# Attention heads and their sums kept raw in device memory, with parts of queries and keys laid out row by row

### What is the reference?

```python
B, S, D = x.shape                      # 2, 1024, 256; HEADS = 16, HEAD_DIM = 16
qkv = jnp.einsum('bsd,ed->bse', x, Wqkv)
q, k, v = jnp.split(qkv, 3, axis=-1)   # each reshaped to (B, S, HEADS, HEAD_DIM)
logits = jnp.einsum('bihd,bjhd->bhij', q, k) * scale + pos_bias[None]
attn = jax.nn.softmax(logits, axis=-1)
out = jnp.einsum('bhij,bjhd->bihd', attn, v).reshape(B, S, D)
return jnp.einsum('bsd,ed->bse', out, Wout)
...
x = x + _L0_attn_ref(_layernorm(x, axis=-1), ...)
x = x + _L0_xattn_ref(_layernorm(x, axis=-1), ctx_768, ...)
x = x + _L0_ffn_ref(_layernorm(x, axis=-1), ...)
```

### What was edited?

Each finished unit is copied to one of four buffers and stored as it is, transposed, in device memory; a block of ones behind the values gives the sums sixteen times over. The transposes and reciprocals in the steps and the second transposes go. In the last three steps, which VectorE and SyncE now run unrolled, the sums are loaded in four batches, inverted, stored and spread over rows, and the heads are loaded and multiplied by them. The output projection is made in two halves, one for each 128 rows of heads, the last head passing through device memory at the end. The parts of queries and keys lie in device memory with the three parts of a row behind one another, and the load patterns are regrouped. Cut to its core:

```diff
-        o_all = sb("o_all", [P, NT, (H + 1) * DH])
+        heads_f = sb("heads_f", [P, CC * TOK + D])
...
-        o_sb = sb("o_sb", [P, 2, D])
+        o_sb = sb("o_sb", [P, UNITS, D])
...
-        d_q = nc.dram_tensor("d_q", (3, H * DH, TOK), BF16, kind="Internal").ap()
-        d_k = nc.dram_tensor("d_k", (3, H * DH, TOK), BF16, kind="Internal").ap()
+        d_q = nc.dram_tensor("d_q", (H * DH, 3, TOK), BF16, kind="Internal").ap()
+        d_k = nc.dram_tensor("d_k", (H * DH, 3, TOK), BF16, kind="Internal").ap()
...
+        d_ho = nc.dram_tensor("d_ho", ((H + 1) * 2 * DH, TOK), F32, kind="Internal").ap()
+        d_inv = nc.dram_tensor("d_inv", (H, TOK), F32, kind="Internal").ap()
+        d_rec = nc.dram_tensor("d_rec", (B, 2 * DH, S), F32, kind="Internal").ap()
...
-        plan = [("oT", 0), ("oT", 1), ("wo", 0), ("oT", 2), ("norm2", 0), ("wo", 1), ("oT", 3), ("wo", 2), ("norm2T", 0),
-                ("norm2", 1), ("wo", 3), ("norm2T", 1)]
-        extras = {4: [("norm2", 2)], 6: [("norm2T", 2)], 7: [("norm2", 3)], 8: [("norm2T", 3), ("norm3", 0)],
+        plan = [("wo", 0), ("wo", 1), ("norm2", 0)] + [("wo", n) for n in range(2, 8)] + [("norm2T", 0), ("norm2", 1)]
+        extras = {2: [("norm2T", 1)], 4: [("norm2", 2)], 6: [("norm2T", 2)], 7: [("norm2", 3)], 8: [("norm2T", 3), ("norm3", 0)],
...
-                sp.dma_start((d_q, d_k)[half][:, e * P:(e + 1) * P, n * 512:(n + 1) * 512].rearrange("r q t -> q r t"),
+                sp.dma_start((d_q, d_k)[half][e * P:(e + 1) * P, :, n * 512:(n + 1) * 512],
...
-                        v = bass.AP(tensor=src.tensor, offset=head * (DH * TOK) + (b * S + part * H * DH * TOK),
-                                    ap=[[step * H * DH * TOK, n], [TOK, DH], [1, S]])
+                        rows_ = [[TOK, n * DH]] if step and n == 3 else [[3 * TOK, DH]] + ([[step * TOK, n]] if n > 1 else [])
+                        v = bass.AP(tensor=src.tensor, offset=head * (3 * DH * TOK) + (b * S + part * TOK), ap=rows_ + [[1, S]])
                         sp.dma_start(dst[row * DH:(row + n) * DH, u, :], v).then_inc(done, 16)
...
+            def store_heads(padded_head, b, o, done):
+
+                v = bass.AP(tensor=d_ho.tensor, offset=padded_head * (2 * DH * TOK) + b * S,
+                            ap=[[D, 4], [TOK, 2 * DH], [1, D]])
+                sp.dma_start(v, o_sb[:, o, :]).then_inc(done, 16)
+
+            def store_unit(it, u):
+
+                sp.wait_ge(heads_out[(u + 1) % 2], it * 2 + u // 2 + 1 + u % 2)
+                store_heads(it * 2 + (u + 1) // 2, (u + 1) % 2, u, heads_stored[u])
+
+            def all_stored(unit):
+
+                for o in range(UNITS):
+                    sp.wait_ge(heads_stored[o], 16 * (2 + (unit + 1 - o) // UNITS))
+
+            def load_raw(k, dst, chunk, rows, cols, done):
+
+                head = 1 + chunk * (H // CC) + rows.start // DH
+                n = (rows.stop - rows.start) // DH
+                v = bass.AP(tensor=d_ho.tensor, offset=(head * 2 + k) * DH * TOK + cols.start,
+                            ap=([[2 * DH * TOK, n]] if n > 1 else []) + [[TOK, DH], [1, cols.stop - cols.start]])
+                sp.dma_start(dst[rows, chunk, cols], v).then_inc(done, 16)
+
+            def load_heads(first, last, done):
+
+                for head in range(first, last):
+                    row = head % (H // CC) * DH
+                    load_raw(0, lnT[:, :, :], head // (H // CC), slice(row, row + DH), slice(0, TOK), done)
+
+            def load_sums(dst, head, n, width, done):
+
+                v = bass.AP(tensor=d_ho.tensor, offset=(2 * head + 3) * DH * TOK,
+                            ap=[[2 * DH * TOK, n], [width, TOK // width], [1, width]])
+                sp.dma_start(dst, v).then_inc(done, 16)
+
+            def spread_inverses(src, head, n, done, stored):
+
+                sp.wait_ge(inverted, stored)
+                v = bass.AP(tensor=d_inv.tensor, offset=head * TOK, ap=[[src.shape[1], src.shape[0]], [1, src.shape[1]]])
+                sp.dma_start(v, src).then_inc(inv_stored, 16)
+                sp.wait_ge(inv_stored, 16 * stored)
+                if n == H // CC:
+                    v = bass.AP(tensor=d_inv.tensor, offset=head * TOK, ap=[[TOK, n], [0, DH], [1, TOK]])
+                    sp.dma_start(sums_T[:, head // (H // CC), :], v).then_inc(done, 16)
+                    return
+                for k in range(head, head + n):
+                    row = k % (H // CC) * DH
+                    v = bass.AP(tensor=d_inv.tensor, offset=k * TOK, ap=[[0, DH], [1, TOK]])
+                    sp.dma_start(sums_T[row:row + DH, k // (H // CC), :], v).then_inc(done, 16)
+
+            def last_unit(b, done, stored):
+
+                sp.wait_ge(inverted, stored)
+                v = bass.AP(tensor=d_rec.tensor, offset=b * (2 * DH * S), ap=[[D, 4], [S, 2 * DH], [1, D]])
+                sp.dma_start(v, inv_unit[:, b, :]).then_inc(inv_stored, 16)
+                load_raw(0, lnT[:, :, :], 1, slice(P - DH, P), slice(b * S, (b + 1) * S), done)
+                sp.wait_ge(inv_stored, 16 * stored)
+                sp.dma_start(sums_T[P - DH:P, 1, b * S:(b + 1) * S], d_rec[b, DH:2 * DH, :]).then_inc(done, 16)
 
...
-            with sp.Fori(0, STEPS - 1) as it:
+            def attention(it):
...
+                    store_unit(it, u)
+
+            for o in range(UNITS):
+                sp.sem_inc(heads_stored[o], 16)
+            with sp.Fori(0, STEPS - 3) as it:
+                attention(it)
+            all_stored(H - 1)
+            load_sums(sums_a, 0, H // 2, P, sums_in[0])
+            load_raw(0, lnT[:, :, :], 0, slice(0, P), slice(0, TOK), chunk_in)
+            attention(STEPS - 3)
+            spread_inverses(sums_a, 0, H // 2, chunk_in, 1)
+            attention(STEPS - 2)
+            all_stored(2 * (H - 4) - 1)
+            load_sums(sums_b, H // 2, 4, P // 2, sums_in[1])
+            load_heads(H // 2, H - 4, first_in)
+            store_unit(STEPS - 1, 0)
+            spread_inverses(sums_b, H // 2, 4, first_in, 2)
+            all_stored(2 * (H - 2) - 1)
+            load_sums(sums_d, H - 4, 2, P // 4, sums_in[2])
+            load_heads(H - 4, H - 2, first_in)
+            store_unit(STEPS - 1, 1)
+            spread_inverses(sums_d, H - 4, 2, first_in, 3)
+            store_unit(STEPS - 1, 2)
+            all_stored(2 * (H - 1) - 1)
+            load_sums(sums_c, H - 2, 1, DH, sums_in[3])
+            load_heads(H - 2, H - 1, first_in)
+            store_unit(STEPS - 1, 3)
+            spread_inverses(sums_c, H - 2, 1, first_in, 4)
+            all_stored(2 * H - 2)
+            last_unit(0, first_in, 5)
+            sp.wait_ge(heads_out[1], STEPS * 2 + 1)
+            store_heads(H, 1, 0, heads_stored[0])
+            all_stored(2 * H - 1)
+            last_unit(1, second_in, 6)
...
-            step(pool.memset(v_all[:, :, :, DH:32], 0.0))
-            pool.memset(v_all[:, :, :, DH:DH + 1], 1.0).then_inc(v_zeroed, 1)
+            pool.memset(v_all[:, :, :, DH:32], 1.0).then_inc(v_zeroed, 1)
...
+            def scale(chunk, g):
+
+                cols = slice(g * 512, (g + 1) * 512)
+                pool.tensor_tensor(lnT[:, chunk, cols], lnT[:, chunk, cols], sums_T[:, chunk, cols], ALU.mult).then_inc(pool_scaled, 1)
+
...
+                    if scales and k % 2 == 1:
+                        pool.wait_ge(chunk_in, 32)
+                        scale(0, u)
...
+            pool.wait_ge(second_in, 32)
+            scale(1, 2)
+            scale(1, 3)
...
-                        heads((u - 1) % 2)
-            act.wait_ge(pv_done, (STEPS * UNITS + 1) * TPB)
-            heads(1)
-
-            turned_group("oT", 0)
-            turned_group("oT", 1)
+                        act.wait_ge(heads_stored[u], (it + 1) * 16)
+                        act.activation(o_sb[:, u, :], ps[:, 7, 0:D][:, ::-1], ACT.Copy).then_inc(heads_out[1], 1)
...
-                    pe.wait_ge(finished, it * UNITS + u + 1)
+                    pe.wait_ge(heads_out[o], it * 2 + u // 2 + 1)
...
-            def turn(wait, o):
-
-                pe.wait_ge(heads_out if o else dve_heads, wait)
-                for t in range(2):
-                    last = pe.transpose(ps[:, 6 + o, D + t * P:D + (t + 1) * P], o_sb[:, o, t * P:(t + 1) * P], ident[:, :])
-                last.then_inc(turned, 1)
-
...
-                    if i % TPB == TURN_AT:
-                        turn(it * (UNITS // 2) + (i // SPAN + 1), (i // TPB + 1) % 2)
...
-            def turn_heads(b_, k, c):
-
-                for i in range(4):
-                    last = pe.transpose(b_[:, i * P:(i + 1) * P], o_all[:, 4 * k + i, DH + c * P:DH + (c + 1) * P], ident[:, :])
+            def project(b_, n, c):
+
+                for i in range(2):
+                    last = pe.matmul(b_[:, i * D:(i + 1) * D], lnT[:, c, (2 * n + i) * P:(2 * n + i + 1) * P],
```

(194 more changed lines are left out.)

52 lines of the change are left out of this document (16 added, 36 removed).

### What did one profiled run look like?

How to read it: one execution, slowest core, us unless ns; L and a number is a source line. 1 busy time by engine, 2 the same in 40 slices (tenths; PEclk the granted TensorE clock), 3 DMA queues, 4 the chain that set the end, 5 groups by cost and what they waited for, 6 DMA issues and landing times.

```text
span 584.4 us, 15109 instructions
## 1 busy us (share of the span) xinstructions
PE 554.0 (95%) x5555; PEld 325.4 (56%) x5556; DVE 454.3 (78%) x839; ACT 357.5 (61%) x459; POOL 271.3 (46%) x199
## 2 busy tenths in 40 slices
PE   8789998899999999999999999999999999978998
PEld 7674355344444444444444447656766678832486
DVE  3746623799999999999999995789698858378863
ACT  2644665799999999999999993222323232252200
POOL 3074662566666667666766665332533242120200
PEclk9999999899999999999999999999999999999999
DMA  9802554444444444434444400200000000000052
GB/s 236 249 16 85 190 168 166 141 150 149 146 149 146 149 147 147 146 121 128 129 135 147 145 13 3 76 1 1 0 2 1 1 0 2 2 0 1 19 155 82
DMA packets 31791, 54.67 MB, mean 94 GB/s; under 512 B 6028, under 2 KB 20700, under 8 KB 31756
## 3 DMA queue, kind: packets, MB, share of 16 engines
q1 hardware_dynamic: 29632, 53.18, 29.3%
q10 hardware_dynamic: 2124, 1.03, 0.9%
HBM read 45.45 MB, written 8.75 MB: 93 GB/s over the span
## 4 chain that ended last, share of the span: by engine, by line
PE 46%; SPq 21%; DVE 14%; issue 8%; DMA 6%; ACT 4%; POOL 1%; DVEq 0%; ACTq 0%; POOLq 0%
SPq L459 18%; PE ps L1160 8%; PE ps L1148 6%; PE ps L1012 6%; PE ps L1030 5%; PE ps L987 5%; PE ps L1216 5%; DMA side<-d_bound 3%; DVE ring L1550 2%; PE ps L873 2%; DMA xt<-in_x_dram 2%; PE ps L1077 2%; DVE ring L1365 2%; SPq L469 1%; ACT ring L800 1%
## 5 line engine op out<-in xcount | busy, mean ns | idle before, releaser
L1365 DVE TENSOR_TENSOR ring<-ps,side 128x1024 f32<-128x1024 f32 x192 | 226.5, 1218 | 29.1 <-PE ps L1012 26.0
L800 ACT ACTIVATE ring<-ring 128x1024 f32<-128x1024 f32 x192 | 192.2, 1058 | 4.5 <-DVE ring L1365 3.9
L603 POOL TENSOR_TENSOR ring<-ring,xn_f 128x1024 f32<-128x1024 f32 x64 | 153.5, 2398 | 88.7 <-ACT ring L795 88.7
L1012 PE MATMUL ps<-side 97*32 97x512 bf16 x2048 | 140.4, 382 | 8.4 <-DVE ring L1365 3.4
L1030 PE MATMUL ps<-ring,v_st 128*32 128x256 f32 x2048 | 134.0, 381 | 0.4 <-ACT ring L800 0.3
L1030 PEld LDWEIGHTS ps<-ring,v_st 128*32 128x32 f32 x2048 | 61.3, 110 | 52.7 <-ACT ring L800 1.6
L1012 PEld LDWEIGHTS ps<-side 97*32 97x32 bf16 x2048 | 47.0, 96 | 74.6 <-DVE ring L1365 15.7
L795 ACT ACTIVATE ring<-ps 128x1024 f32<-128x1024 f32 x64 | 65.0, 1016 | 3.6 <-PE ps L1012 3.6
L660 POOL TENSOR_TENSOR ring<-ring,x_s 128x1024 f32<-128x1024 f32 x16 | 30.4, 1901 | 78.6 <-DVE x_s L1433 78.6
L837 ACT ACTIVATE ring<-ring 128x1024 f32<-128x1024 f32 x16 | 16.9, 1058 | 77.0 <-DVE ring L1473 77.0
L1160 PE MATMUL ps<-xvw,ring 128*128 128x256 f32 x256 | 58.0, 380 | 0.6 <-ACT ring L708 0.6
(11 more groups left out here) (214 smaller groups left out, 633.9 us busy)
## 6 DMA issues: line engine op xcount, KB each, us to landing
side<-d_line SPq DMA_DIRECT2D x16, 832.0 KB, 11.4
xn_f<-d_eline SPq DMA_DIRECT2D x16, 576.0 KB, 12.1
d_k<-side SPq DMA_DIRECT2D x8, 384.0 KB, 2.5
d_q<-ring SPq DMA_DIRECT2D x8, 384.0 KB, 2.6
side<-d_q SPq DMA_DIRECT2D x32, 96.0 KB
side<-d_k SPq DMA_DIRECT2D x32, 96.0 KB
xt<-in_x_dram SPq DMA_DIRECT2D x4, 512.0 KB, 12.2
side<-d_q SPq DMA_DIRECT2D x32, 64.0 KB
```

The lines of the kernel that those rows point to most:

```text
L603: pool.tensor_tensor(r_, r_, eslab[:, u // 2, jt * P:jt * P + S], ALU.mult).then_inc(factor_done, 1)
L800: act.activation(r_, r_, ACT.Exp).then_inc(exp_done, 1)
L1012: last = pe.matmul(ps[32 * c:32 * c + 32, 2 * slot_of[gi] + q, :], st_k[0:STACK, u, jt * P + 32 * c:jt * P + 32 * c + 32], st_q[0:STACK, u ...
L1365: dve.tensor_tensor(ring[:, g % TPB, :], ps[:, 2 * slot_of[g]:2 * slot_of[g] + 2, :].rearrange("p a b -> p (a b)"), slab[:, u // 2, at:at ...
```

### How fast was the old version?

| what | value |
|---|---|
| time, median of 3 | 585.93 us (585.63 to 587.45) |
| the profiled execution's own time, and its span | 586.13 us, 584.4 us |
| busy: TensorE, VectorE, ScalarE, GpSimd | 554.0, 454.3, 357.5, 271.3 us |
| first scores matmul, end of the last weighted matmul | 96.38, 352.31 us |
| first logits matmul of the cross-attention | 373.49 us |
| a quarter of the output projection (16 matmuls of wo), TensorE | 3.62 us |
| landing, from issue: a bias slab of 832 KB | 11.4 us (median of 16) |
| landing, from issue: a store of 384 KB of query parts | 2.6 us (median of 8) |

### What was predicted before the run?

The prediction took ScalarE to set the pace in the steps of self-attention. Steps 2, loads 2 and what follows 1 us gained, minus 2 us for late sums, gave 3 us gained: 583.0 us, between 578.5 and 587.5.

### What happened to the run time?

Run time went up by 2.0%.

The change made the kernel slower: 597.99 us (median of 4, 596.25 to 601.22) against 586.39 us for the kernel before (585.63 to 587.45), a ratio of 1.020 with a 95% interval of 1.017 to 1.024. The profiled execution, the longest of the four, took 601.22 us, with a span of 599.4 us against 584.4.

What follows compares the result with a forecast made beforehand.

Steps and rivals of the forecast that it cites:

- the wait for the sums: Fifth tile of the last self-attention step: VectorE waits for sums, expected about 3 us late; 2 us lost.
- what follows self-attention: Last weighted matmul to first logits: 4.2 us of second transposes go, three trips through device memory come; 1 us gained.
- the steps: Eight self-attention steps: removing transposes, reciprocals and products only removes what ScalarE still waits for; 2 us gained.
- the loads: Near the start, regrouped loads spread better over transfer engines, ending the scores' 1.99 us wait; about 2 us gained.
- the ring: Last step of self-attention: hides part of the sums' lateness of about 3 us, leaving 2 us lost.
- three trips through device memory: Last unit, behind the steps: some 2.6 us each, plus scaling; half of the projection, twice 3.62 us, covers most.
- The strongest way to a slower time: Sums 8 us late, last trips 5 us longer than covered, no gain from the loads: about 590 us; slower had 0.16.

### Why was the prediction wrong?

The prediction was 583.0 us, 3 us faster, within 578.5 to 587.5; measured were 598.0 us. The step that failed is the wait for the sums, counted at 2 us lost, where it made the last step 11.7 us longer. The term for what follows self-attention had the wrong sign (1 us gained, 5.9 lost), those for the steps and the loads were too small, and two costs were not in the sum: GpSimd in the way of VectorE, and a lower clock.

**The main cause: the wait for the sums in the last step.** The prediction said that VectorE, in the last step, would find its second batch of sums "about 3 us late, of which the ring hides part: 2 us lost". It was 11.0 us late, and ScalarE stood still for 10.4 us of them; the last step came out 11.7 us longer. With two of the batches merely taken eight and seven tiles later, the kernel fell from 1.020 to 1.007 of the time before, and self-attention from 262.2 to 252.0 us. Two things were missed. First, the ring of eight tiles hid 0.6 us and not 1 of 3: ScalarE ran out of work 2.5 us after VectorE had stopped, and got the next tile only 1.9 us after the sums had come. Second, the load, issued 1.5 us after it was wanted, was 9.5 us in flight: the prediction saw a slab and a stack ahead of it, but not the stores of heads. Their pattern has an outermost dimension of 4, and they backed up a part of the transfer engines by some 7 us. With the loads of sums split into one for each head, 96 of 128 pieces arrived by 325 us, and the last 32, behind a store of heads, after 331. With the stores spread instead, each split into four, the flight of the sums fell from 9.5 to 4.1 us and the wait to 6.7 us. What remained there was order: the load was issued 2.6 us after it was wanted.

The Trainium skill, page "DMA: Bandwidth & Descriptors", section "Why a DMA increments its semaphore by 16 and not by 1", says that a transfer is split over the largest number up to 16 that divides the slowest dimension on both its sides, and, where SyncE or ScalarE issues it, over the lowest-numbered engines. The traces agree: by this rule 4 of 16 engines carry the stores, and a quarter of the pieces (32 of 128) was held up behind them; from 326 to 331 us of the trace after the change, the 16 engines together were busy for 23.4% of the time, near the share of four.

**What follows self-attention.** The prediction counted 1 us gained, as half of the projection would cover three trips through device memory. Instead, 5.9 us were lost before the first exponential of the cross-attention. The cover did not last: TensorE waited 1.20 and 2.09 us for the scaled heads, and the first residual sum came 7.85 us after the last weighted matmul, 4.69 before. The three trips themselves took 8.6 us (363.21 to 371.82), near the 7.8 that were counted, but SyncE started them 3.6 us after the last unit's copy was done (359.57), as it first waited for another store to land. And a cost was not seen at all: GpSimd's new products, and its fills and sum, which before ran outside the layer norms, now ran beside them and stretched them from 5.1 to 8.7 us and from 5.0 to 7.3 us. With the last products moved to VectorE and the batches of sums taken late, the norms took 5.1 and 5.0 us again, and the kernel came to 587.14 us, a ratio of 0.997 (0.993 to 1.001).

The Trainium skill, page "SBUF — State Buffer", section "Who interferes with whom", says that VectorE and GpSimd share a pair of ports, and that a VectorE operation with two inputs there, beside a GpSimd operation that reads there, or one in a two-port mode, waits for the whole of a GpSimd operation that came first. The trace agrees: a VectorE operation with two such inputs, of 0.16 us elsewhere, took 2.31 us and ended with GpSimd's sum.

**The clock, not foreseen.** In the last step the granted clock was 0.50, the lower of TensorE's levels of 1.2 and 2.4 GHz, for 5 us behind the wait. Behind the first exponential of the cross-attention another 2.4 us were lost; eight matmuls took 5.81 us instead of 3.60, where the granted clock was 0.63, after a stretch in which TensorE was busy for 6.07 of 9 us.

**The steps.** The prediction gave 2 us to the removed transposes and small operations, as that was all that ScalarE waited for. The steps fell from 31.2 to 30.5 us, about 5 us over seven. ScalarE remained the pace, as said; but the 2.0 us of waits listed for it over 190 us were only half of what there was to win. The records of its exponentials overlap by 0.11 us when nothing is late (starts 0.95 us apart, 1.06 us long), and a wait is listed only from the end of a record. Over six steps 18 exponentials of the kernel before started 4.1 us late altogether, of which 2.0 us were listed; after the change it was 0.3 us.

**The loads.** Here 2 us were foreseen, from the wait at the start. The new layout of queries and keys alone, in the kernel before, gave 4.2 us (ratio 0.993), nearly all in the first step, where its trace is 3.3 us shorter: the mechanism was right, the size too small. The wait of 1.99 us went, as said, and with it a stretch of 3.4 us at the lower clock right behind it, which the prediction did not count. The full change lost most of the gain again: ScalarE's first copy waited 2.76 us for a mark that SyncE sets only after its first loads.

The strongest way to a slower time, both new waits long, is what happened. It was priced at 590 us, with the first wait at 8 us where 11.0 came. By the prediction's own terms (2 us gained in the steps, 7 lost by a wait of 8 of which 1 is hidden, 5 lost against 4.2 gained behind self-attention) it comes to some 592 us. Slower had a chance of 0.16.

### What carries over to other kernels?

A load on which an engine of a tightly coupled pipeline waits must be priced by when its issue comes in the queue, and by how full the queues of the engines are that carry it; where the pattern of an often repeated store has a small outermost dimension, look whether a few engines carry all of it, as the loads behind it then wait for them. Put the wait where the data will surely be there: here one line, two batches taken later, was worth 1.3%. When work moves to GpSimd, look at what VectorE does in those microseconds.

### What was not expected of the hardware?

A store of 32 KB, 2.0 us in flight when the queues had nearly drained (the inverses of the second batch after the change: issue 330.23, next step of SyncE 332.20), took 9.7 us when it was issued at 325.70, with the load of sums one unit earlier, behind the head stores. A reciprocal of 128 x 256 values takes VectorE 1.70 us, where a copy of the same shape takes 0.41; two of them stand between the last heads and the first residual sum.
